# Layer 2's feed-forward: rows normalised by ScalarE, position biases' rows made a stage earlier, up values rounded in another order

**Profile.** How to read it: one execution, slowest core, us unless ns; L and a number is a source line. 1 busy time by engine, 2 the same in 40 slices (tenths; PEclk the granted TensorE clock), 3 DMA queues, 4 the chain that set the end, 5 groups by cost and what they waited for, 6 DMA issues and landing times. The chain is left out here.

```text
span 1892.6 us, 24241 instructions
## 1 busy us (share of the span) xinstructions
PE 1488.6 (79%) x8568; PEld 880.3 (47%) x8568; DVE 1299.8 (69%) x2437; ACT 1025.9 (54%) x1963; POOL 214.7 (11%) x486
## 2 busy tenths in 40 slices
PE   3496558989999998597099979982999766999697
PEld 2364334435555554342074445651566443555365
DVE  5665995568988884748842356658899566774686
ACT  5374893526666665249623256541343452666796
POOL 3000000003333222000000020000000003332000
PEclk9688667979999999799598989995999786999899
DMA  4000002832322210200002000001000182620000
GB/s 104 1 7 15 1 1 93 266 99 70 96 76 70 70 35 2 96 0 1 0 0 78 0 15 1 1 8 39 1 1 1 63 182 67 96 44 2 1 18 28
DMA packets 48716, 82.66 MB, mean 44 GB/s; under 512 B 12285, under 2 KB 35581, under 8 KB 46501
## 3 DMA queue, kind: packets, MB, share of 16 engines
q1 hardware_dynamic: 27764, 58.83, 12.1%
q10 hardware_dynamic: 20064, 20.19, 3.3%
q0 software_dynamic: 768, 2.10, 0.8%
HBM read 59.56 MB, written 21.39 MB: 43 GB/s over the span
## 5 line engine op out<-in xcount | busy, mean ns | idle before, releaser
L936 ACT ACTIVATE l1a_pt<-l1a_st_ps 128x384 f32<-128x384 f32 (+1 forms) x384 | 178.8, 531 | 116.8 <-PE l1a_st_ps L841 115.0
L1010 DVE TENSOR_REDUCE l1a_top<-l1a_s_ps 128x2 f32<-128x768 f32 (+3 forms) x256 | 199.6, 819 | 38.2 <-PE l1a_s_ps L821 36.0
L785 POOL TENSOR_SCALAR_AFFINE_SELECT l1a_pt<-l1a_pt 128x256 f32<-128x256 f32 x256 | 101.4, 410 | 479.6 <-ACT l1a_pt L936 479.6
L936 ACT ACTIVATE l3a_pt<-l3a_st_ps 128x384 f32<-128x384 f32 (+1 forms) x192 | 90.2, 534 | 60.9 <-PE l3a_st_ps L841 59.5
L841 PE MATMUL l1a_st_ps<-l_qs,l_ks 98*128 98x512 bf16 (+3 forms) x512 | 113.7, 303 | 11.2 <-ACT l1a_pt L936 10.1
L815 PE MATMUL l1a_s_ps<-l_ks,l_qs 96*128 96x384 bf16 (+3 forms) x512 | 109.6, 319 | 12.2 <-PEq L207 5.0
L1010 DVE TENSOR_REDUCE l3a_top<-l3a_s_ps 128x2 f32<-128x768 f32 (+3 forms) x128 | 99.5, 820 | 25.6 <-PE l3a_s_ps L821 24.7
L856 PE MATMUL l1a_o_ps<-l1a_pt,l_v 128*32 128x512 f32 (+3 forms) x1024 | 84.5, 449 | 5.1 <-DVE l1a_o L1044 5.1
L1509 DVE CUSTOM_DVE_ANT_0 l2a_probs<-l2a_s_ps,bias_table 128x512 f32<-128x512 f32 (+3 forms) x128 | 56.1, 487 | 38.0 <-PE l2a_s_ps L1381 37.0
L815 PE MATMUL l3a_s_ps<-l_ks,l_qs 96*128 96x384 bf16 (+3 forms) x256 | 55.1, 320 | 26.2 <-PEq L393 22.4
L2492 PE MATMUL f_f_ps<-f_w_down,f_pool_a 128*128 128x256 f32 x96 | 22.8, 400 | 60.5 <-DVE f_pool_a L2309 60.5
(11 more groups left out here) (491 smaller groups left out, 3612.1 us busy)
## 6 DMA issues: line engine op xcount, KB each, us to landing
l_ks<-k SPq DMA_DIRECT2D x192, 64.0 KB, 2.3
l_qs<-q SPq DMA_DIRECT2D x192, 64.0 KB, 2.3
q<-l1p_parts ACTq DMA_DIRECT2D x16, 384.0 KB, 3.3
k<-l1p_parts ACTq DMA_DIRECT2D x16, 384.0 KB, 3.2
l_ks<-k SPq DMA_DIRECT2D x48, 128.0 KB, 5.0
l_qs<-q SPq DMA_DIRECT2D x48, 128.0 KB, 7.3
q<-l3p_parts ACTq DMA_DIRECT2D x8, 384.0 KB, 3.9
k<-l3p_parts ACTq DMA_DIRECT2D x8, 384.0 KB, 4.7
```

The source lines that it names most:

```text
L785: pool.affine_select(out=tiles, in_=tiles, compare_op=ALU.is_ge, fill=0.0, base=0, pattern=[[0, 2], [1, P]], channel_multiplier=-1).then_i ...
L936: act.activation(pt[:, p % NB, i % 2, lo:hi], st_ps[:, n % 3, 0:hi - lo], ACT.Exp).then_inc(exped, 1)
L1010: ins = dve.tensor_reduce(col[:, :, qb], s_ps[:, slot:slot + 2, lo:hi], AX.X, ALU.max, negate=True)
```

**Old kernel.**

| what | us |
|---|---|
| time, median of 3 runs (lowest to highest) | 1896.33 (1887.82 to 1897.24) |
| profiled execution: its own time | 1895.06 |
| profiled execution: span of the trace | 1892.6 |
| TensorE / VectorE / ScalarE busy in the span | 1488.6 / 1299.8 / 1025.9 |
| `ffn1`: first instruction of VectorE | 763.43 |
| `ffn1`: activations' scale computed on VectorE | 786.21 |
| `ffn1`: first gate product on TensorE | 794.68 |
| `ffn1`: scale of the up values ready for ScalarE | 901.81 |
| `ffn1`: VectorE's first product of gated and up values | 910.13 |
| `ffn1`: scale of the product computed | 944.86 |
| `ffn1`: first addition of the down projection to `h` | 952.92 |

**Task.**

```python
def _L1_ffn_ref(x, w_gate, w_up, w_down):            # x: layernorm of h, (4, 512, 256)
    # act_qdq: one scale for the whole tensor, max|x| / 32767; round, clip, times the scale
    # lpbq_dequant: 4-bit weights, one scale for 32 values, rounded and multiplied back
    x = act_qdq(x)
    up = act_qdq(x @ lpbq_dequant(w_up).T)            # 768 wide
    gate = act_qdq(x @ lpbq_dequant(w_gate).T)
    sig = fixed_qdq_u16(jax.nn.sigmoid(gate))
    gate = act_qdq(gate * sig)
    o = act_qdq(gate * up)
    return o @ lpbq_dequant(w_down).T
...
def _L2_attn_ref(x, Wq, Wkv, Wo, bo, rel_emb):
    ...
    bias = rel_emb[buckets]                           # (512, 512, 8), by the distance j - i
    bias = bias.transpose(2, 0, 1)[None] * bias_scale
    sim = sim + bias
    ...
```

**Modification.** In `ffn1` the 16 row tiles are normalised by ScalarE (scale `rstd`, bias `less` = -mean*rstd) and no longer by VectorE, which rounds the gate weights first and takes the activations' maximum after it. The 8 bias rows are made and stored to HBM in `project_heads`, with a one-hot product after its third projection product. So `ffn1` only reads them back, behind the load of the gate weights, each weight load has a semaphore of its own, and the turn of the gate weights stands between the fourth and the fifth bias product. The up values' scale is computed before the last gated product on VectorE; VectorE cuts three row blocks of up values (before: four) ahead of its products and ScalarE the other three; and the order of ScalarE's work is written out. The clearing of the semaphores stands ahead of `project_heads` and no longer ahead of `ffn1`.

```diff
@@ -188,6 +189,9 @@
         wm = [s.sb(f"w{n}", [P, KT, D]) for n in range(4)]
         wv, wv_mean = s.sb("wv", [P, KT, NV]), s.sb("wv_mean", [P, KT, HV])
         xt_ps, f_ps, v_ps = s.ps("xt_ps", [P, KT, SEQ]), s.ps("f_ps", [P, 4, SEQ]), s.ps("v_ps", [P, 2, SEQ])
+        e, oh, rows = s.sb("e", [32, HEADS]), s.sb("oh", [32, SEQ]), s.sb("rows", [HEADS, BIAS_LEN])
+        bias_in, bias_made, rows_ready, rows_out = (s.sem("bias_in"), s.sem("bias_made"), s.sem("rows_ready"),
+                                                    s.sem("rows_out"))
...
@@ -211,7 +215,12 @@
                 for n in range(4):
                     sp.dma_start(wm[n][:], w["mats"][n][0]).then_inc(w_in[n], 16)
                 sp.dma_start(wv[:], w["wv"]).then_inc(wv_in, 16)
+                sp.dma_start(e[:], w["rel_emb"]).then_inc(bias_in, 16)
+                sp.dma_start(oh[:], w["onehot"]).then_inc(bias_in, 16)
+                sp.wait_ge(rows_ready, 2)
+                sp.dma_start(w["bias_dram"], rows[:]).then_inc(rows_out, 16)
                 move_parts(sp, stacks, stored, F)
+                sp.wait_ge(rows_out, 16)
 
...
@@ -249,6 +258,7 @@
                 normalise(0)
                 dve.memset(stacks.one[:], 1.0).then_inc(stacks.one_set, 1)
                 dve.memset(v_all[:, :, :, KEPT:DV], 1.0)
+                dve.memset(rows[:, SEQ:BIAS_LEN], NEG).then_inc(rows_ready, 1)
                 normalise(1)
                 for n in range(N):
...
@@ -301,6 +311,9 @@
                         mid(n - 1)
                     if n >= 2:
                         store(n - 2)
+                    if n == 2:
+                        act.wait_ge(bias_made, 1)
+                        act.activation(rows[:, 0:SEQ], v_ps[0:HEADS, 0, :], ACT.Copy).then_inc(rows_ready, 1)
...
@@ -323,6 +336,8 @@
 
                 def values(b):
                     pe.wait_ge(wv_ready, KT)
+                    if b == 0:
+                        pe.wait_ge(rows_ready, 2)
                     for t in range(TPB):
...
@@ -345,6 +360,9 @@
                             ins = pe.matmul(f_ps[:, n % 4, :], wm[f // 2][:, k, f % 2 * P:(f % 2 + 1) * P],
                                             xt[:, b % 2, k, :], start=(k == 0), stop=(k == KT - 1))
                         ins.then_inc(projected, 1)
+                        if n == 2:
+                            pe.wait_ge(bias_in, 32)
+                            pe.matmul(v_ps[0:HEADS, 0, :], e[:], oh[:], start=True, stop=True).then_inc(bias_made, 1)
                     if b + 1 < BATCH:
...
@@ -2134,7 +2152,7 @@
     CHUNK = 2 * P
     CHUNKS = TOK // CHUNK
     AHEAD = 4
-    LATE_CUT = 4
+    LATE_CUT = 3
     with ExitStack() as stack:
         s = Space(nc, stack, "f1")
         norm = Norm(s, stats)
@@ -2157,14 +2175,12 @@
         top, alltop = s.sb("top", [P, 5]), s.sb("alltop", [P, 5])
         scale, inv, factor = s.sb("scale", [P, 5]), s.sb("inv", [P, 5]), s.sb("factor", [P, 3])
         magic, back = s.sb("magic", [P, 1]), s.sb("back", [P, 1])
-        e, flip = s.sb("e", [32, HEADS]), s.sb("flip", [P, P])
-        at = NW * FLAT + HEADS * SEQ
-        oh, rows = spare[0:32, at:at + SEQ], spare[0:HEADS, at + SEQ:at + SEQ + BIAS_LEN]
+        flip, less = s.sb("flip", [P, P]), s.sb("less", [P, NT])
...
@@ -2182,19 +2198,17 @@
 
             @block.sync
             def _(sp):
-                sp.dma_start(e[:], a["L2_attn_rel_emb"]).then_inc(bias_in, 16)
-                sp.dma_start(oh, a["bucket_onehot"]).then_inc(bias_in, 16)
-                for n, name in enumerate(("gate", "up", "down")):
-                    sp.dma_start(raw[n], a["L1_w" + name].rearrange("p a b -> p (a b)")).then_inc(loaded, 16)
-                sp.wait_ge(rows_ready, 2)
-                sp.dma_start(bias_dram, rows).then_inc(rows_out, 16)
-                sp.wait_ge(rows_out, 16)
+                def load(n, name):
+                    sp.dma_start(raw[n], a["L1_w" + name].rearrange("p a b -> p (a b)")).then_inc(loaded[n], 16)
+
+                load(0, "gate")
                 sp.dma_start(flipped, bass.AP(tensor=bias_dram.tensor, offset=0,
                                               ap=[[1, P], [BIAS_LEN, HEADS], [1, SEQ]])).then_inc(spread, 16)
+                load(1, "up")
+                load(2, "down")
 
             @block.gpsimd
             def _(pool):
-                pool.memset(rows[:, SEQ:BIAS_LEN], NEG).then_inc(rows_ready, 1)
                 pool.memset(flip[:], 0.0).then_inc(flip_made, 1)
                 pool.wait_ge(flip_made, 1)
                 pool.affine_select(out=flip[:], in_=flip[:], compare_op=ALU.not_equal, fill=1.0, base=1 - P,
...
@@ -2208,13 +2222,15 @@
             @block.vector
             def _(dve):
                 norm.moments(dve)
+                dve.scalar_tensor_tensor(out=less[:], in0=norm.mean[:], scalar=-1.0, in1=norm.rstd[:], op0=ALU.mult,
+                                         op1=ALU.mult).then_inc(less_ready, 1)
                 c = Chain(dve, chain)
                 w = Chain(dve, w_chain)
 
                 def cut_weights(n):
                     v = raw[n].rearrange("p (b e) -> p b e", e=BLOCK)
                     shape = [P, FLAT // BLOCK, BLOCK]
-                    dve.wait_ge(loaded, 16 * NW)
+                    dve.wait_ge(loaded[n], 16)
                     w(dve.tensor_reduce(wtop[:], v, AX.X, ALU.max, apply_absolute_value=True))
                     w(dve.tensor_scalar(wtop[:], wtop[:], 1.0 / 7, 1e-12, ALU.mult, ALU.max))
                     w(dve.reciprocal(winv[:], wtop[:]))
@@ -2243,11 +2259,9 @@
                     return dve.tensor_reduce(tops[:, 0, f:f + 1], gate[:, f, :], AX.X, ALU.max,
                                              apply_absolute_value=True)
 
-                for i in range(NT):
-                    ins = norm.tile(dve, xn[:, i, :], h, i)
-                c(ins)
+                cut_weights(0)
+                dve.wait_ge(normed, NT)
                 dve.tensor_reduce(top[:, X:X + 1], flat, AX.X, ALU.max, apply_absolute_value=True).then_inc(topped, 1)
-                cut_weights(0)
                 scales(X)
                 for b in range(BATCH):
                     part = xn[:, b * TPB:(b + 1) * TPB, :]
@@ -2272,10 +2286,10 @@
                         dve.tensor_reduce(top[:, UP:UP + 1], tops[:, 1, :], AX.X, ALU.max).then_inc(topped, 1)
                     dve.wait_ge(sig_ready, f + 1)
                     c(dve.tensor_scalar(sg, sg, HALF_GRID, HALF_GRID + 65535.0 / 65536, ALU.add, ALU.min))
+                    if f == IT - 1:
+                        scales(UP)
                     dve.scalar_tensor_tensor(out=g, in0=sg, scalar=-HALF_GRID, in1=g, op0=ALU.add,
                                              op1=ALU.mult).then_inc(gated, 1)
-                    if f == IT - 1:
-                        scales(UP)
                     dve.wait_ge(gated, f + 1)
                     ins = dve.tensor_reduce(tops[:, 2, f:f + 1], g, AX.X, ALU.max, apply_absolute_value=True)
                 c(ins)
@@ -2289,13 +2303,15 @@
                 cut_up(0)
                 cut_up(1)
                 scales(GATED, scale[:, GATE:GATE + 1])
+                cut_up(2)
                 c(dve.tensor_tensor(factor[:, 0:1], scale[:, GATED:GATED + 1], scale[:, UP:UP + 1], ALU.mult))
                 for f in range(IT):
-                    if 2 <= f < LATE_CUT:
-                        cut_up(f)
                     g = gate[:, f, :]
                     dve.wait_ge(again_scaled, f + 1)
-                    dve.wait_ge(up_cut, f + 1)
+                    if f < LATE_CUT:
+                        dve.wait_ge(up_cut, f + 1)
+                    else:
+                        dve.wait_ge(late_ready, f - LATE_CUT + 1)
                     dve.scalar_tensor_tensor(out=g, in0=g, scalar=-MAGIC, in1=up[:, f, :], op0=ALU.add,
                                              op1=ALU.mult).then_inc(multiplied, 1)
                     dve.wait_ge(multiplied, f + 1)
@@ -2326,10 +2342,13 @@
 
             @block.scalar
             def _(act):
-                act.wait_ge(bias_made, 1)
-                act.activation(rows[:, 0:SEQ], y_ps[0:HEADS, 0, :], ACT.Copy).then_inc(rows_ready, 1)
                 norm.root(act)
-                for n in range(HEADS):
+                act.wait_ge(less_ready, 1)
+                for i in range(NT):
+                    act.activation(xn[:, i, :], h[:, i, :], ACT.Identity, bias=less[:, i:i + 1],
+                                   scale=norm.rstd[:, i:i + 1]).then_inc(normed, 1)
+
+                def take_bias(n):
                     act.wait_ge(bias_turned, n + 1)
                     act.activation(table[:, n, :], y_ps[:, n % 2, :], ACT.Copy).then_inc(taken, 1)
 
@@ -2353,7 +2372,10 @@
                                    f_ps[:, 2 * half:2 * half + 2, :].rearrange("p a t -> p (a t)"), ACT.Copy,
                                    scale=scale[:, X:X + 1]).then_inc(copied, 1)
 
-                copy_weights(0)
```

(62 more changed lines are left out.)

**After the run.** Change in run time: -0.61%.

The changed kernel takes 1884.16 us (median of 12 runs, 1879.91 to 1890.12) against 1895.34 us before (12 runs, 1887.82 to 1903.73): ratio 0.9939, 95% interval 0.9926 to 0.9953, so 9 to 14 us faster.

A forecast was written before the change was run, and what follows sets the result against it. Bounds in layer 2's feed-forward: TensorE's wait for bias rows, then back-to-back gate products, then VectorE's rounding. 1896.3 - 5.5 (start) - 7.0 (rounding) + 1.0 (added matmuls) = 1884.8 us; predicted 1885 us, range 1877 to 1894.

The forecast's parts named there:

- the cost outside the feed-forward: Two added fp32 matmuls in the projection's first batch, where TensorE has no gap: about 1 us.
- The start: Start of layer 2's feed-forward: bias rows already in HBM, read-back issued near 764, first activation turn 5.5 us earlier.
- the activations' scale isn't what ends last: Feed-forward start: scale there by 781 to 783, as ScalarE normalises while VectorE rounds gate weights; first turn near 787.
- where the sum had 11.6: Start of the bias products in the feed-forward: read-back issued near 764, expected to land near 775.
- the 3 us that the prediction put there: Feed-forward start: about 3 us for the gate weights ahead of a read-back that took 8.0 us alone.
- the forecast 787: First turn of the activations in the feed-forward: near 787 on the trace's time, 11.8 us after the bias rows land.
- The rounding: End of the feed-forward: six unbroken VectorE pairs of 4.53 us, ScalarE staying ahead, last maximum near 937, 7.0 us earlier.
- the 0.3 us that the sum gave it: Rounding in the feed-forward: the first of six products started near 909.8, where before it was 910.13.
- The added work in the projection: Projection's first batch, where TensorE has no gap: the two added fp32 matmuls cost about 1 us.
- The clearing: Clearing of the semaphores: only moves, with no cost in the sum; the slower-side case had it costlier ahead of the projection.

**Why the prediction was right, and which of its terms were off.**

**The main cause.** The kernel is 11 us faster (1895.34 to 1884.16 us) for two reasons of about equal size, both in layer 2's feed-forward, which takes 14.0 us less in the trace (181.6 to 167.6 us up to the last scale). First, the bias rows are no longer made, stored to HBM and waited for ahead of their read-back: the bias products start 10.7 us into the stage, not 17.3, and the first turn of the activations (their transposition on TensorE, ahead of the gate products) comes 7.4 us sooner. With the rows made late again, ScalarE normalising and the new rounding order, that turn was back at 29.45 us (before 29.07, changed 21.72) and the kernel took 1890.55 us (1898.88 before). Second, VectorE's rounding runs without the wait for ScalarE: 6.6 us, which the new order alone gives just so (97.61 to 90.97 us; 1892.41 us against 1897.34). In the trace 4.5 us of this are given back ahead of and in the projection, and 2.0 us come back up to the feed-forward. By the times alone the rounding order is worth 3 to 9 us and the rows moved alone between -1 and 5 us, so the equal shares rest on the traces.

**The total was right**: 1885 us forecast, 1884.16 measured, "faster" as forecast. That it came out so closely is luck: the gain at the start was 1.9 us larger than its term, the rounding's 0.4 us smaller, and the cost outside the feed-forward 2.5 us (4.5 less the 2.0 that came back), not 1.0.

**The start: predicted 5.5 us, measured 7.4 us.** The mechanism was right: the read-back, issued at once behind the gate weights, sets the start, and the activations' scale isn't what ends last. The size was off in two places. The bias products started 10.7 us into the stage, where the sum had 11.6: sharing the DMA engines with the weights cost the read-back 2.3 us (10.3 us from issue to first product, before 8.0), not the 3 us that the prediction put there without a row. And from the bias products' start to the first turn it took 11.0 us where 11.8 were copied from the trace of before. The sixteen bias matmuls were no faster (5.84 and 3.70 us, before 9.19), but before TensorE waited 0.78 us for ScalarE's copy of the gate weights just ahead of that turn, and now the last eight of them fill this wait; the kernel with the rows moved and the old order of this work still had it. That the turn stands at 787.22, next to the forecast 787, is chance: the stage began 2.1 us later.

Step by step, the store was issued 4.7 us into the stage before, behind the one-hot table's load, its product and a copy on ScalarE; the read-back came 4.5 us later, and the bias products 8.0 us after that. Now the read-back is issued 0.4 us into the stage and takes 10.3 us. So 4.3 us were saved on making the rows and 4.5 us on the wait for their store, and 2.3 us were lost, as the read-back now shares the DMA engines with the weights. In the trace of before, the store of the 20 KB of rows, and DMA traffic until the read-back's issue at 772.66 (the last two figures of a row are the DMA engines' share and GB/s):

```profile
768.12 0.29 SPq L2190 DMA_DIRECT2D bias_rows<-f_up  x1
```

```profile
768.12:771.12 3.00, 0.00 (x0) 0.00 (x0) 2.85 (x10) 0.08 (x1) 0.00 (x0) 0.50 1.01 416
771.12:771.62 0.50, 0.00 (x0) 0.00 (x0) 0.50 (x3) 0.00 (x0) 0.00 (x0) 0.50 0.71 291
771.62:772.66 1.04, 0.00 (x0) 0.00 (x0) 1.04 (x4) 0.00 (x0) 0.00 (x0) 0.50 0.09 34
```

The DMA engines were full for 3.0 of the 4.5 us with the three weight tables of 768 KB each, issued just ahead of the store, and nearly idle for the last 1.0 us. Whether storing and reading back the rows ahead of the weights, still in the feed-forward, would have saved much of this wait is a rival to moving them that no run tests.

The Trainium skill ("DMA: Bandwidth & Descriptors", section "Anatomy of one DMA — SWDGE (gpsimd) path") puts the fixed part of a DMA near 2.0 us, mostly the receipt of the write, heaviest for HBM. That is for transfers issued by GpSimd. Here, issued by SyncE, the wait for the store was longer, 4.5 us before and 4.9 us with the rows made late, but it stood behind the weights' traffic, so no run here shows the fixed part by itself.

**ScalarE's normalisation: no term of its own, measured 0.5 us in the trace.** It takes 7.97 us for 16 tiles, 0.50 us each, against 5.26 us on VectorE. It runs beside VectorE's weights and so costs nothing, but it brings little: with VectorE normalising the kernel took 1885.19 us and the stage 168.1 against 167.6 us, as bias products keep TensorE busy meanwhile. That VectorE is early enough either way has to do with the moved rows too: their copy no longer stands ahead of the square root on ScalarE, and VectorE's wait for that root fell from 3.35 to 0.28 us. The Trainium skill ("ScalarE: Activation LUTs", section "Rules for kernel authors") budgets 0.3 us for an activation with a bias per partition and 0.83 ns for an element; that is an estimate of 0.51 us for 256 elements, and the trace agrees (0.50 us).

**The rounding: predicted 7.0 us, measured 6.6 us.** Right in mechanism: six pairs of 4.5 us without a wait, ScalarE always ahead. The up values' scale came 1.9 us sooner, not the 2.2 us of the product that it now stands ahead of, for VectorE waits 0.31 us for GpSimd's maximum; and the first product did not gain the 0.3 us that the sum gave it, as ScalarE scales four blocks of up values (8.05 us) ahead of it, not three.

**The added work in the projection: predicted 1.0 us, measured up to 3.3 us.** This step failed. The one-hot product (which picks each distance's bias row) does take 1.02 us in a stretch without gaps, as predicted. But the projection grew from 94.9 to 98.2 us. With only the clearing of the semaphores moved it took 96.5 us, so 1.7 us go with the rows: 1.0 us in the first batch of four, where the product stands, and 0.7 us net in later ones. There a wait for ScalarE's copies of 0.65 to 0.92 us stands ahead of the second batch's value products in all four traces with the rows moved, and in none of the four without; what delays ScalarE there was not looked into. The rest is mostly the clock: behind the first turn TensorE's granted clock was 0.50, its lower level of 1.2 GHz, for longer, after an idle gap of 6.7 us in place of 5.5 us; in the second 5 us it was 0.95 before and 0.74 in the changed kernel. That the product's place is not to blame is shown by the kernel with it ahead of the first turn, which took 1886.0 us and 98.1 us in the projection. Whether the longer idle time or scatter holds the clock down was not settled: the kernel with the rows made late, again idle for 5.5 us only, had 0.63 and a projection of 96.5 us, 1.6 us more than before with the same code in it.

**The clearing: "only moves", and its own time did.** It adds 1.2 us ahead of the projection, and the idle time ahead of the feed-forward falls from 1.37 to 0.30 us. The whole stretch from the attention's first product to the feed-forward took 364.0 to 366.0 us in the five traces with the clearing moved and 367.1 to 368.6 us in the other three, which is most of the 2.0 us that came back. Whether it also brings the late clock is the question left open above.

**What to carry to other kernels.**

A small table that goes through HBM to be read back in another layout costs its making, two transfers and the wait between them, the more so behind large loads; make it a stage earlier, where only its engines' time counts, and let the consumer start with the read. When two engines alternate on a rounding, count for each product what both still owe: here two roundings given a better place and a fixed order on ScalarE removed a wait of 4.05 us and two roundings of 1.22 us from between the products. A matmul put into a gapless stretch is paid in full, and its neighbours' waits may move as well, so read the stage that receives the work in the trace and not only the one that loses it.

**What the runs showed of the hardware.**

- The time until TensorE's clock comes back at a stage's start is worth as much as the work put there: the same 32 fp32 products of 128x512 took 15.4 us in two traces with a granted clock of 0.95 in the second 5 us behind the first turn, and 16.6, 16.8 and 17.0 us with 0.72, 0.67 and 0.63.
- The read-back of 2048 KB repeats within 0.1 us when nothing else moves: 8.04, 8.06, 8.00 and 8.02 us from its issue to the first bias product in four kernels; issued right behind 768 KB of gate weights and ahead of two more such tables it took 10.31, 10.09, 10.20 and 10.14 us.
- A 20 KB store issued behind 2.3 MB of loads by the same engine held up what waited for it for 4.54, 5.21, 4.91 and 4.89 us; in the first of these the DMA engines' share was 1.01 for the first 3.0 us.
- The stretch from the gate's inverse scale to the product's, in which no data is loaded or stored, repeats within 0.01 us from trace to trace (90.97, 90.97, 90.97, 90.98 and 90.98; 97.61 three times), while the stretch from the last projection's first turn to the last attention's first exponential scatters from 106.7 to 113.0 us.
